# A decoder layer on eight cores: which weight pieces come first, which are projected natively, and who copies the turned products

### What does this kernel compute?

```python
x = x + attn(layernorm(x), Wqkv, bqkv, Wo, bo)      # 1 head of 128, called the own attention below
x = x + xattn(layernorm(x), ctx, mask, position_bias, ln_weight, w_q, w_k, w_v, w_out)
x = x + ffn(layernorm(x), base_W, router_W, lora_A, lora_B)

# xattn: 32 heads of 128
h  = rmsnorm(y, ln_weight)
q, k, v = h @ w_q.T, ctx @ w_k.T, ctx @ w_v.T       # each 128 x 4096, weights 4096 x 512
score = where(mask, q k^T + position_bias, -inf)
out   = y + (where(mask, softmax(score), 0) v) @ w_out.T     # y = layernorm(x)

# ffn: 8 experts, top 2, LoRA of rank 16
base = h @ base_W.T; logits = h @ router_W.T
out  = h + base + 2 * sum_e gate_e * (h @ lora_A[e]) @ lora_B[e]      # gate_e: renormalised top 2
```

### Which lines change?

- The pieces come in another order: K0 and V0 first, and among the later ones more Q pieces ahead of the V pieces.
- K1, K2, K4, K5, K6 are native (before: K0, K1, K2, K3, K5, K6). So 27 pieces are split instead of 26, and 11 products are turned instead of 10.
- K0 is one transfer, behind qkv, given, x and ctx (before: two halves, the first of them ahead of all others).
- ScalarE takes the native K1 and K2 and keeps the turned K0, Q0, Q2, Q3, Q6; before, VectorE did all of these.
- K and V rings of 4 tiles instead of 5.
- The router's and the LoRA-A products (136 columns) stand beside the first 136 base columns in one bank and one product of 272 columns; the other 376 base columns are one product instead of parts of two. The output is added and stored in parts of 376 and 136 columns instead of 256 and 256.
- The first warm-up products of TensorE read zeros set by VectorE and no longer the identity made by GpSimd.
- The lists of all engines are written anew.

```diff
 PIECES = (
-    "K0 K1 K2 K3 V0 Q0 Q1 Q2 K4 Q3 Q4 Q5 V1 V2 V3 K5 V4 Q6 O0 O1 K6 V5 K7 Q7 O2 V6 O3 O4 V7 O5 O6 O7 "
+    "K0 V0 K1 K2 Q0 Q1 V1 Q2 Q3 K3 Q4 Q5 Q6 K4 V2 K5 V3 V4 V5 O0 K6 Q7 O1 K7 V6 V7 O2 O3 O4 O5 O6 O7 "
 )
-DIRECT = {("K", 0), ("K", 1), ("K", 2), ("K", 3), ("K", 5), ("K", 6)}
+DIRECT = {("K", 1), ("K", 2), ("K", 4), ("K", 5), ("K", 6)}
-TAKEN_BY = {piece: "dve" if piece in DIRECT else "act" for piece in PRODUCTS}
+DIRECT_BY_DVE = {("K", 4), ("K", 5), ("K", 6)}
+TAKEN_BY = {piece: "dve" if piece in DIRECT_BY_DVE else "act" for piece in PRODUCTS}
+KEPT_BY_ACT = {("K", 0), ("Q", 0), ("Q", 2), ("Q", 3), ("Q", 6)}
+KEPT_BY = {piece: "act" if piece in KEPT_BY_ACT else "dve" for piece in TURNS}
+KEPT_AS = {piece: [p for p in TURNS if KEPT_BY[p] == KEPT_BY[piece]].index(piece) + 1 for piece in TURNS}
-KV_RING = 5
+KV_RING = 4
+FIRST = (4,)
     "sp": [
-        "first.0 x ctx given qkv.0 qkv.1 bias.0 first.1 piece.1 mask piece.2 wo piece.3 piece.4 piece.5 piece.6",
+        "qkv.0 given.0 x qkv.1 ctx first.0 piece.1 piece.2 wo piece.3 piece.4 piece.5 piece.6 mask piece.7 bias.0",
...
     "pe": [
-        "warm_up.9 warm_up.10 project.K.0.0 own_rows project.K.0.1 warm_up.5 own_qkv spread_rows own_turn_qk",
-        "project.K.0.2 own_scores project.K.0.3 project.K.1.0 own_turn project.K.1.1 own_weigh project.K.1.2",
-        "own_out project.K.1.3 project.K.2.0 project.K.2.1 project.K.2.2 project.K.2.3 cross_rows project.K.3.0",
+        "warm_up.9 warm_up.15 own_rows warm_up.4 own_qkv spread_rows own_turn_qk warm_up.2 own_scores",
+        "project.K.0.0 project.K.0.1 project.K.0.2 project.K.0.3 warm_up.1 own_turn project.V.0.0 project.V.0.1",
+        "turn.K.0 own_weigh project.V.0.2 own_out project.V.0.3 project.K.1.0 project.K.1.1 project.K.1.2",
+        "project.K.1.3 project.K.2.0 cross_rows project.K.2.1 project.K.2.2 project.K.2.3 project.Q.0.0",
...
     "act": [
-        "ctx given_high own_rows own_turn_qk own_exp own_turn own_weigh high.0.0 cross_rows high.0.1 high.1.0",
+        "given_high own_rows ctx high.0.0 high.0.1 own_turn_qk high.1.0 high.1.1 own_exp own_turn take.K.0",
+        "keep.K.0 own_weigh take.V.0 high.2.0 high.2.1 cross_rows take.K.1 high.3.0 high.3.1 take.K.2 high.4.0",
...
     "dve": [
-        "own_norm ctx_low given_low own_qkv bias_x mask bias_mask.0 own_top keep.K.0 own_inverse own_out keep.K.1",
-        "cross_norm keep.K.2 low.0.0 cross_low low.0.1 keep.K.3 low.1.0 low.1.1 low.2.0 low.2.1 bias_mask.1",
+        "zeros own_norm given_low ctx_low own_qkv low.0.0 low.0.1 own_top low.1.0 own_inverse low.1.1 bias_x",
+        "own_out cross_norm low.2.0 low.2.1 cross_low low.3.0 low.3.1 mask low.4.0 low.4.1 bias_mask.0 low.5.0",
...
-        ROUTED_BANK, FFN_BANK = PRODUCT_BANK[0], (PRODUCT_BANK[1], SCORES)
+        ROUTED_BANK, BASE_BANK = PRODUCT_BANK
+        OUT_PART = ((BASE_BANK, slice(0, C - ROUTED), slice(ROUTED, C)),
+                    (ROUTED_BANK, slice(ROUTED, 2 * ROUTED), slice(0, ROUTED)))
...
             def warm_up(n):
-                pe.wait_ge(ident_ready, 1)
+                pe.wait_ge(zeros_ready, 1)
                 for _ in range(n):
-                    pe.matmul(WARM[:, 0:P], ident[:, :], ident[:, :], start=True, stop=True)
+                    pe.matmul(WARM[:, 0:P], mid[:, :], mid[:, :], start=True, stop=True)
...
+                def routed_and_base(part, c):
+                    first = part[:, ROUTED * c:ROUTED * (c + 1)]
+                    away = BASE_AT + C * c - ROUTED * c
+                    return bass.AP(first.tensor, first.offset, [list(first.ap)[0], [away, 2], [1, ROUTED]])
                 def routed_half(h):
-                    to = ROUTED_BANK[:, 0:ROUTED]
+                    to = ROUTED_BANK[:, 0:2 * ROUTED]
...
                 def base(c):
-                    for h, to in enumerate(FFN_BANK):
-                        at = slice(C * c + C // 2 * h, C * c + C // 2 * (h + 1))
-                        three_pass(to[:, 0:C // 2], [t[:, cols(c)] for t in rows_t], [t[:, at] for t in ffn_s],
-                                   c == 0, False)
+                    at = slice(BASE_AT + C * c + ROUTED, BASE_AT + C * (c + 1))
+                    three_pass(BASE_BANK[:, 0:C - ROUTED], [t[:, cols(c)] for t in rows_t], [t[:, at] for t in ffn_s],
+                               c == 0, False)
...
+            def keep(kind, g):
+                act.wait_ge(turned, TURN[kind, g] + 1)
+                after(act, scores_done, g - (1 if kind == "Q" else KV_RING - 1))
+                to = qt[g % 2] if kind == "Q" else kt[g % KV_RING]
+                act.copy(to[:, :], TURN_BANK[TURN[kind, g] % 2][:, :]).then_inc(turn_copied["act"], 1)
```

More of the change, by code:

```diff
@@ L48 @@
 TURN = {piece: t for t, piece in enumerate(TURNS)}
+KEPT_BY_ACT = {("K", 0), ("Q", 0), ("Q", 2), ("Q", 3), ("Q", 6)}
+KEPT_BY = {piece: "act" if piece in KEPT_BY_ACT else "dve" for piece in TURNS}
+KEPT_AS = {piece: [p for p in TURNS if KEPT_BY[p] == KEPT_BY[piece]].index(piece) + 1 for piece in TURNS}
 SLOTS = 8
 HI_SLOTS = 3
-KV_RING = 5
+KV_RING = 4
 OT_RING = 4
 BIAS_RING = 3
+FIRST = (4,)
+QKV_PARTS = 2
 ORDER = {
     "sp": [
[4 rows of a table removed]
[4 rows of a table added]
     ],
     "pool": [
-        "tie_order constants root.0 root.1 residual root.2",
+        "constants tie_order root.0 root.1 residual root.2",
     ],
     "pe": [
[22 rows of a table removed]
-        "sum_columns ffn",
+        "warm_up.9 warm_up.15 own_rows warm_up.4 own_qkv spread_rows own_turn_qk warm_up.2 own_scores",
[22 rows of a table added]
     ],
     "act": [
-        "ctx given_high own_rows own_turn_qk own_exp own_turn own_weigh high.0.0 cross_rows high.0.1 high.1.0",
[10 rows of a table removed]
+        "given_high own_rows ctx high.0.0 high.0.1 own_turn_qk high.1.0 high.1.1 own_exp own_turn take.K.0",
[11 rows of a table added]
     ],
     "dve": [
-        "own_norm ctx_low given_low own_qkv bias_x mask bias_mask.0 own_top keep.K.0 own_inverse own_out keep.K.1",
[10 rows of a table removed]
+        "zeros own_norm given_low ctx_low own_qkv low.0.0 low.0.1 own_top low.1.0 own_inverse low.1.1 bias_x",
[10 rows of a table added]
     ],
@@ L156, in decoder_kernel @@
         slot_hi = [sb(f"w_hi{s}", [P, PIECE], F32R) for s in range(HI_SLOTS)]
[L158 to L161, removed]
+        BASE_AT, LORA_B_AT, FFN = KC * ROUTED, KC * ROUTED + PIECE, KC * ROUTED + PIECE + C
+        FFN_PART = (slice(BASE_AT, BASE_AT + HALF_PIECE), slice(BASE_AT + HALF_PIECE, LORA_B_AT), slice(0, BASE_AT),
+                    slice(LORA_B_AT, FFN))
+        hi_at = region(FFN)
+        ffn_hi = put("ffn_hi", hi_at, [P, FFN], F32R)
+        ffn_at = region(FFN)
+        ffn_raw, ffn_lo = put("ffn", ffn_at, [P, FFN]), put("ffn_lo", ffn_at, [P, FFN], F32R)
         ffn_s = [ffn_hi, ffn_lo]
@@ L181, in decoder_kernel @@
         residual = x_biased
-        given_at = region(QKV + 2 * C)
-        given, given_lo = put("given", given_at, [1, QKV + 2 * C]), put("given_lo", given_at, [1, QKV + 2 * C], F32R)
+        GIVEN = QKV + 2 * C
+        given_at = region(GIVEN)
+        given, given_lo = put("given", given_at, [1, GIVEN]), put("given_lo", given_at, [1, GIVEN], F32R)
         qt = [sb(f"qt{i}", [P, C]) for i in range(2)]
@@ L189, in decoder_kernel @@
         v = [put(f"v{i}", at, [P, C]) for i, at in enumerate(v_at)]
-        given_s = [put("given_hi", v_at[0], [1, QKV + 2 * C], F32R), given_lo]
+        given_s = [put("given_hi", v_at[0], [1, GIVEN], F32R), given_lo]
         bias = [sb(f"bias{i}", [P, C]) for i in range(BIAS_RING)]
@@ L236, in decoder_kernel @@
         x_loaded, ctx_loaded, wo_loaded = (sem(f"{n}_loaded") for n in ("x", "ctx", "wo"))
-        qkv_loaded = [sem(f"qkv_loaded{h}") for h in range(2)]
-        first_loaded = [sem(f"first_loaded{h}") for h in range(2)]
+        qkv_loaded = [sem(f"qkv_loaded{h}") for h in range(QKV_PARTS)]
+        first_loaded = [sem(f"first_loaded{n}") for n in range(len(FIRST))]
         mask_loaded = sem("mask_loaded")
-        given_loaded, b_o_spread, ln_w_spread = sem("given_loaded"), sem("b_o_spread"), sem("ln_w_spread")
+        given_loaded = [sem(f"given_loaded{i}") for i in range(3)]
+        b_o_spread, ln_w_spread = sem("b_o_spread"), sem("ln_w_spread")
         given_hi_ready, given_lo_ready = sem("given_hi_ready"), sem("given_lo_ready")
@@ L263, in decoder_kernel @@
         piece_done = sem("piece_done")
-        turned, turn_copied = sem("turned"), sem("turn_copied")
+        turned = sem("turned")
+        turn_copied = {e: sem(f"turn_copied_{e}") for e in ("act", "dve")}
         product_taken = {e: sem(f"product_taken_{e}") for e in ("act", "dve")}
@@ L276, in decoder_kernel @@
         last_half, acc_ready, rest_ready = sem("last_half"), sem("acc_ready"), sem("rest_ready")
-        ones_ready = sem("ones_ready")
+        ones_ready, zeros_ready = sem("ones_ready"), sem("zeros_ready")
```

(103 more changed lines are left out.)

### What did one profiled run look like?

One profiled execution on the slowest core, in us unless ns is written; L12 is line 12 of the kernel. 1 busy time (PEld: TensorE's weight loads), 2 busy tenths in 40 slices (PEclk: granted clock), 3 DMA queues, 4 the chain that ended last, 5 costly groups with the idle time before them and its releaser, 6 DMA issues.

```text
span 145.0 us, 2442 instructions; the slowest of 8 cores (143.9 to 145.0 us)
## 1 busy us (share of the span) xinstructions
PE 138.0 (95%) x846; PEld 120.2 (83%) x846; DVE 115.5 (80%) x167; ACT 99.9 (69%) x201; POOL 4.4 (3%) x14
## 2 busy tenths in 40 slices
PE   3999997999999999999999999999999999999981
PEld 3997695998888889888899898998888888788970
DVE  0072533889799999999967999999999999992882
ACT  3060120285685999999999998699999999960210
POOL 3010000400000000000000000000000000000100
PEclk9999999999999999999999999999999999999997
DMA  4899999999999999999999999999999990000002
GB/s 105 224 272 337 311 332 349 389 303 330 353 341 339 358 332 350 355 326 353 328 314 317 330 327 323 336 373 326 335 326 356 348 317 41 0 0 5 2 0 72
DMA packets 7501, 39.25 MB, mean 271 GB/s; under 512 B 961, under 2 KB 1217, under 8 KB 3394
## 3 DMA queue, kind: packets, MB, share of 16 engines
q1 hardware_dynamic: 7346, 38.97, 80.3%
q10 hardware_dynamic: 144, 0.13, 0.3%
HBM read 38.84 MB, written 0.26 MB: 270 GB/s over the span
## 4 chain that ended last, share of the span: by engine, by line
PE 77%; DMA 11%; DVE 4%; SPq 4%; issue 1%; POOL 0%; DVEq 0%; ACT 0%
PE bank L384 17%; PE bank L386 17%; PE bank L385 17%; DMA wo<-in_w_o 11%; PE bank L466 7%; PE bank L390 6%; PE bank L520 5%; PE bank L506 5%; SPq L307 1%; PE bank L448 1%; SPq L303 1%; PE bank L565 1%; SPq L321 1%; DVE acc L781 1%; DVE rows L792 1%
## 5 line engine op out<-in xcount | busy, mean ns | idle before, releaser
L809 DVE TENSOR_TENSOR w_lo<-w,w_hi 128x1024 fp32r<-128x1024 f32 x52 | 61.6, 1219 | 2.1 <-ACT w_hi L652 1.9
L652 ACT CAST w_hi<-w 128x1024 fp32r<-128x1024 f32 x52 | 52.9, 1048 | 8.2 <-DMA w<-in_weights 8.2
L466 PE MATMUL bank<-ctx,w 128*128 128x128 f32 x192 | 23.3, 275 | 0.0
L466 PEld LDWEIGHTS bank<-ctx,w 128*128 128x128 f32 x192 | 22.5, 192 | 0.6 <-issue 0.5
L384 PE MATMUL bank<-w_hi,ctx_hi 128*128 128x512 f32 x40 | 16.6, 414 | 0.0
L386 PE MATMUL bank<-w_hi,ctx_lo 128*128 128x512 f32 x40 | 15.7, 393 | 0.0
L385 PE MATMUL bank<-w_lo,ctx_hi 128*128 128x512 f32 x40 | 15.6, 390 | 0.0
L384 PE MATMUL bank<-w_hi,ot_hi 128*128 128x512 f32 (+1 forms) x36 | 14.0, 390 | 0.0
L386 PE MATMUL bank<-w_hi,ot_lo 128*128 128x512 f32 (+1 forms) x36 | 13.3, 369 | 0.0
L385 PE MATMUL bank<-w_lo,ot_hi 128*128 128x512 f32 (+1 forms) x36 | 13.3, 369 | 0.0
L384 PE MATMUL bank<-w_hi,rows_t_hi 128*128 128x512 f32 x32 | 13.3, 415 | 0.0
(11 more groups left out here) (145 smaller groups left out, 213.0 us busy)
## 6 DMA issues: line engine op xcount, KB each, us to landing
w<-in_weights SPq DMA_DIRECT2D x31, 1024.0 KB, 18.4
bias<-in_pos_bias SPq DMA_DIRECT2D x8, 256.0 KB, 18.2
w<-in_weights SPq DMA_DIRECT2D x2, 512.0 KB, 7.6
ffn<-in_w_base SPq DMA_DIRECT2D x1, 1024.0 KB, 18.0
qkv<-in_w_qkv SPq DMA_DIRECT2D x2, 384.0 KB, 7.8
ffn<-in_w_routed SPq DMA_DIRECT2D x1, 272.0 KB, 19.4
x_rows<-in_x SPq DMA_DIRECT2D x1, 256.0 KB, 5.8
ctx<-in_ctx_t SPq DMA_DIRECT2D x1, 256.0 KB, 6.5
```

What stands on the lines that cost most here:

```text
L466: ins = pe.matmul(to[:, cols(m)], slot_raw[s][:, at:at + P], ctx_raw[:, cols(c)], start=c == 0 and m == 0, stop=c == KC - 1, skip_group_ch ...
L652: act.copy(slot_hi[j % HI_SLOTS][:, at], slot_raw[i % SLOTS][:, at]).then_inc(hi_ready, 1)
L809: dve.tensor_tensor(slot_lo[i % SLOTS][:, at], slot_raw[i % SLOTS][:, at], slot_hi[j % HI_SLOTS][:, at].bitcast(F32), ALU.subtract).then_i ...
```

### How fast was the old version?

| | before |
|---|---|
| time, median of 3 runs | 146.68 us (146.44 to 146.68) |
| the profiled execution: its time, span of its slowest core | 146.78 us, 145.0 us |
| spans of the 8 cores | 143.9 to 145.0 us |
| TensorE busy | 138.0 us, 95% |
| VectorE busy | 115.5 us, 80% |
| ScalarE busy | 99.9 us, 69% |
| DMA | 39.25 MB, mean 271 GB/s |
| chain that ended last | TensorE 77%, DMA 11% (w_o), VectorE 4% |

### What was expected?

TensorE was taken as the bound: natives, splits, turns and attention work make some 108 us, 24.1 to 132.2. An earlier K1 and 107.9 us left gave 131.8, -0.4 us, tail nothing: 146.2 us, range 145.0 to 147.6.

### Did it help?

Run time stayed within half a per cent, up by 0.35%.

The changed kernel took 147.02 us (median of 20 runs) against 146.44 us for the kernel before in the same session; ratio 1.0035, 95% interval 1.0024 to 1.0047, that is 0.35 to 0.69 us slower.

What follows compares the result with a forecast made beforehand.

Steps and rivals of the forecast that it cites:

- the head: Up to K1: K0, V0, one turn and the attention's products end at 23.7 to 24.7 us, centre 23.8.
- 0.1 us less TensorE work behind it: From K1 on: one native piece fewer (3.6 us), one split K piece and its turn more (3.2); 107.9 us left.
- the tail: End of the kernel: some +0.2 us for wider router products against -0.2 us for fewer base products, together nothing.
- TensorE bounds the kernel: Where the change acts: TensorE never idles after the self-attention's output product, from 24.1 to 132.2 us.
- the terms listed for these 108 us: TensorE after 24.1 us: 4.25 natives (3.6 each), 25 splits (2.8), 10 turns (0.45), 22 us of scores, weighing and spreads.
- ScalarE and VectorE have room for the shared copies: Both near full from 50 us on, but four halves split in their idle start pay for copies moved to ScalarE.
- The strongest way to the other side: Head: short attention products and copies wait behind K0 and V0; K1 at 25 us, kernel 147.5 us; slower overall given 0.30.
- the second term: In the tail: three base products instead of six save 0.2 us.

### Why was the prediction wrong?

The prediction was a gain of 0.3 us in the head (up to the first native piece, K1), 0.1 us less TensorE work behind it and nothing in the tail: 146.2 us. Measured was a loss of 0.51 us (ratio 1.0035).

**The main cause is the rearranged ffn at the end of the kernel.** With the ffn alone put back as it was, the changed kernel ran at 1.0002 of the kernel before (0.9979 to 1.0025); with the rearranged ffn alone put into the kernel before, it ran at 1.0023 (1.0006 to 1.0041), 0.44 us more on the mean core. From the last column-sum product to the end of the span the profiles say 13.16 us before, 13.53 us after, 13.17 us and 13.52 us in these two. In the trace two terms of it stand clear: some 0.1 us because the router products are 272 columns wide and lie behind a cast of ScalarE, and 0.14 us because the first output part is 376 columns; the time saved on the base products bought nothing.

Step by step:

- *TensorE bounds the kernel from the own attention's output product to the ffn.* Right: it is full in both traces, and in the kernel before that stretch takes 108.95 us on the mean core from the start of the product (1.1 us long), close to the 108 us given for the work behind its end. But the terms listed for these 108 us add up to 111.8. From the start of one product to that of the next the slowest core has 15.2 us of native pieces (listed: 15.3), 71.3 of split ones (70), 3.8 of turns (4.5) and 17.2 of scores, weighing and spreads (22): the last term was too large by almost 5 us. It is in both kernels and drops out of the difference.
- *In the kernel before the product ends at 24.1 us; in the changed one K0, V0, a turn and the attention's products are done and K1 starts at 23.8 us, with 107.9 us of work left and not 108: 0.4 us sooner.* Oversized. K1 starts at 24.0 us on the slowest core and at 23.54 us on the mean core, while the product of the kernel before ends at 23.38 us on the mean core and not at 24.1. So the head loses 0.16 us there. The work behind makes up for it: up to the first column-sum product it takes 107.31 us before and 107.04 us after, 0.27 us less where 0.1 was forecast. The last column-sum product comes 0.14 us sooner in these two profiles; over all executions with the old ffn the head and the middle give 0.07 us on the mean core and nothing on the slowest, which is the one that counts. (The slowest cores of the two profiles alone, 131.90 and 131.54 us at that product, would have made the forecast look right by luck.) What was misread is the head of the kernel before: the idle 1.0 us ahead of the product, waiting for w_o, was read off the slowest of the eight cores. Only two others waited for it at all, 0.29 and 0.15 us; the first core showed this, without a wait:

```profile
22.14 1.02 PE L448 MATMUL bank<-wo,own_ot 128*128 128x512 f32 x2
```

  There was therefore much less idle time to win than one core promised. And an early start can be lost again behind a transfer. Five cores started the product before 21.5 us, two in the changed kernel and three in the one with the old ffn besides. Three of them lost 0.4 to 0.6 us by the column sums, most of it at 30.5 to 30.9 us, where the first Q product waits; on the earliest, VectorE was late there with a piece that had landed at 26.3 us. Two lost nothing. The most was lost by a core with an ordinary start: with the old ffn it started the product at 21.8 us and took 110.5 us to the column sums instead of 109.1. Its chain, in the stretch from 24 us:

```profile
7.53 25.89 DMA w<-in_weights
33.54 0.91 issue
34.45 1.05 ACT w_hi L676
35.50 0.49 ACT taken L696
```

  A transfer that landed at 33.4 us held ScalarE's cast, and through it the copy that TensorE's turn at 36.04 us needs. Against a core without such a loss that cost 0.26 us; 0.84 us more were lost between 113.5 and 116.4 us, behind a transfer that landed at 110.0 us. The span of that core was the longest of the eight, 145.4 us. Other cores of kernels with the old order of pieces also show 109.5 to 109.9 us, so this is not the new order's alone.
- *ScalarE and VectorE have room for the shared copies.* Borne out as far as it goes: ScalarE is busy 106.0 us instead of 99.9, and the kernel with all of that and the ffn as it was is no slower than the kernel before.
- *The tail: +0.2 us for wider router products, -0.2 us for three base products instead of six, together nothing.* This step failed. It took the second term as time on the path. The base products fill the time in which ScalarE casts the second half of the turned rows; shortened from 0.71 to 0.52 us, they leave TensorE waiting (0.26 us for the cast), and the router products behind gain nothing: in both kernels their first weight load starts 0.05 us behind the end of the cast. What stays is the width of the router products: widened alone in the kernel before, they made the stretch up to VectorE's first use of them 0.10 us longer (0.08 us on most cores), half of the 0.2 forecast. In the whole change this stretch is 0.13 us longer, but 0.03 of that is there with the old ffn too. And a term was left out: the output comes in parts of 376 and 136 columns, so VectorE's first output addition waits for a 376-column product behind four others, 1.11 us after the first of them instead of 0.97 us with parts of 256; the stretch from the gated product to this addition was 2.21 or 2.22 us in all three kernels with these parts and 2.07 us in all three without. The rest, some 0.1 us between the issue of the last store and the end, is not settled: the store cut back to halves alone brought it from 2.43 only to 2.35 us, inside its scatter.
- *The strongest way to the other side: the attention's short products held up behind K0 and V0, K1 starting at 25 us.* It did not come: K1 starts at 24.0 us in the slowest core of the profile. The kernel did get slower, but by another cause.

On the width of a product: in rows of products that each load their own weights, at the full granted clock (2.4 GHz), one starts 0.11 us after the other at 136 columns, 0.11 to 0.12 at 256, 0.125 at 272 and 0.17 to 0.175 at 376. The Trainium skill, page "TensorE: Matmul & The Clock Gate", section "Back-to-back issue gap", gives N / 2.4 + 2.5 ns for an isolated product; as an estimate that is 59, 109, 116 and 159 ns for these widths. The trace agrees within 0.02 us from 256 columns on, though these products are no isolated ones, and is nearly twice as long at 136; there the measurement decides. The same section says that a stream of weight loads and products is paced by both, which fits that side. Where a 136-column product follows wider ones, the next starts 0.06 to 0.07 us behind it (131.84 to 131.90 us in the column sums of the kernel before), so the 0.11 us of the rows are not the time of its columns. In such a row columns up to 256 are nearly free here, and those beyond are not: 272 adds 0.01 to 0.02 us to each of twelve products, 376 adds 0.05 to 0.06.

### What carries over to other kernels?

Merging small products into wide ones saves TensorE time (0.19 us here), but at the end of a kernel what matters is the distance to the first use of each result. Before counting a saving there, look at what the engine waits for behind it: a product that fills another engine's latency is worth nothing when shortened. Where an output leaves in parts, the first addition waits for the first part in full plus what stands before it; equal parts gave it sooner here than 376 and 136. And a wait read from the slowest core's trace should be looked up on the other cores before it is counted as gain.

### What did the runs show that was not expected?

The longest stretch of the kernel, from the own attention's output product to the column sums, has the same instructions on each core and yet took 108.8 to 110.5 us, most cores at one of two nearly fixed values (108.8 to 108.96 us with the old lists, 109.12 to 109.19 us with the new) and single ones 0.1 to 1.4 us above. The kernel's time is that of the slowest core, which lay 0.62 us above the mean core on average in the kernel before (144.97 against 144.35 us over 29 executions) and in the changed one (145.26 against 144.64 us over 18). That scatter is larger than every single term of this change, which is why the stretches of the tail up to the last store, the same within 0.05 us on all cores, said more than the ratios.
